# Experts' down products: rows transposed into accumulators 3 and 2, which end each step first, and transposed as each accumulator is evicted

**Profile.** How to read it: one execution, slowest core, us unless ns; L and a number is a source line. 1 busy time by engine, 2 the same in 40 slices (tenths; PEclk the granted TensorE clock), 3 DMA queues, 4 the chain that set the end, 5 groups by cost and what they waited for, 6 DMA issues and landing times.

```text
span 7639.5 us, 143564 instructions
## 1 busy us (share of the span) xinstructions
PE 7329.0 (96%) x45405; PEld 6558.6 (86%) x45406; DVE 5056.8 (66%) x8017; ACT 2895.1 (38%) x4875; POOL 907.8 (12%) x1347
## 2 busy tenths in 40 slices
PE   8958999999999999999999999999999999999998
PEld 5547888888889999888779999988778999999998
DVE  6767766677666665577656665577666766567755
ACT  2324335433443334333443334433343333433343
POOL 2330010100110010100111001100111001010011
PEclk9979999999999999999999999999999999999999
DMA  3333446544664445544564446544564445644465
GB/s 119 110 102 137 163 174 198 179 169 162 205 187 144 145 164 178 165 156 161 186 204 143 155 147 192 168 161 161 174 197 158 149 145 186 188 143 146 154 193 165
DMA packets 684166, 1247.69 MB, mean 163 GB/s; under 512 B 50560, under 2 KB 286480, under 8 KB 683920
## 3 DMA queue, kind: packets, MB, share of 16 engines
q1 hardware_dynamic: 584240, 935.24, 37.3%
q0 software_dynamic: 99680, 310.10, 12.3%
HBM read 841.86 MB, written 405.38 MB: 163 GB/s over the span
## 4 chain that ended last, share of the span: by engine, by line
PE 89%; DVE 1%; issue 1%; ACT 0%; DMA 0%; POOL 0%; DVEq 0%; ACTq 0%; POOLq 0%; SPq 0%
PE pair L1755 58%; PE pair L1788 30%; PE pair L1876 1%; DVE wl L1354 1%; PE pair L1857 0%; DVE sil L1357 0%; ACT wh L1109 0%; DVE xl L1354 0%; DMA raw<-hd 0%; DMA part<-x_rows,id_g 0%; POOL out_x L1993 0%; DVE sums L1623 0%; DVE hid L1357 0%; PE pair L1866 0%; ACT sums L1109 0%
## 5 line engine op out<-in xcount | busy, mean ns | idle before, releaser
L1755 PE MATMUL pair<-xh,wh 128*128 128x272 f32 (+2 forms) x9408 | 2503.0, 320 | 43.3 <-issue 18.0
L1755 PE MATMUL pair<-xh,wl 128*128 128x272 f32 (+2 forms) x9408 | 2503.7, 320 | 5.8 <-issue 5.8
L1755 PE MATMUL pair<-xl,wh 128*128 128x272 f32 (+2 forms) x9408 | 2504.1, 320 | 0.0
L1354 DVE TENSOR_TENSOR wl<-raw,wh 128x512 fp32r<-128x512 f32 (+1 forms) x1875 | 1275.4, 700 | 963.6 <-ACT wh L1109 962.1
L1755 PEld LDWEIGHTS pair<-xh,wh 128*128 128x128 f32 x9408 | 1560.1, 188 | 169.2 <-issue 41.1
L1755 PEld LDWEIGHTS pair<-xh,wl 128*128 128x128 f32 x9408 | 1560.8, 189 | 133.4 <-issue 6.0
L1755 PEld LDWEIGHTS pair<-xl,wh 128*128 128x128 f32 x9408 | 1559.0, 188 | 124.3
L1109 ACT ACTIVATE wh<-raw 128x512 fp32r<-128x512 f32 (+1 forms) x1875 | 1149.1, 636 | 1357.8 <-PE pair L1755 653.4
L1788 PE MATMUL pair<-wl,wh 128*128 128x272 f32 (+2 forms) x4704 | 1257.6, 321 | 0.0
L1788 PE MATMUL pair<-wh,wl 128*128 128x272 f32 (+2 forms) x4704 | 1257.3, 321 | 0.0
L1788 PE MATMUL pair<-wh 128*128 128x272 f32 (+2 forms) x4704 | 1140.7, 325 | 53.8 <-DVE wl L1354 40.1
(11 more groups left out here) (253 smaller groups left out, 5486.8 us busy)
## 6 DMA issues: line engine op xcount, KB each, us to landing
raw<-in_L_ffn_w SPq DMA_DIRECT2D x226, 1024.0 KB, 7.7
raw<-hd SPq DMA_DIRECT2D x720, 272.0 KB, 3.6
hd<-hid SPq DMA_DIRECT2D x112, 1088.0 KB, 4.4
hd<-sil SPq DMA_DIRECT2D x112, 816.0 KB, 6.8
raw<-w2s SPq DMA_DIRECT2D x256, 256.0 KB, 3.2
w2v<-in_L_ffn_w POOLq DMA_DIRECT2D x113, 512.0 KB, 3.6
xg<-in_L_ffn_w POOLq DMA_DIRECT2D x113, 512.0 KB, 4.3
w2s<-w2v POOLq DMA_DIRECT2D x112, 512.0 KB, 5.1
```

Source lines behind the costliest of these rows:

```text
L1354: return V.tensor_tensor(out, a, b, ALU.subtract)
L1755: mm = pe.matmul(to[:, c, 0:hi - lo], entry(w, e)[:, ks], x[:, e, k, lo:hi], start=begin and k == 0 and i == 0, stop=k == KH - 1 and i == ...
```

**Starting point.**

| what | value |
|---|---|
| device time, median of 3 runs | 7640.91 us (7623.68 to 7661.85) |
| span of the profiled execution | 7639.5 us |
| TensorE (PE) busy | 7329.0 us, 96% |
| VectorE (DVE) busy | 5056.8 us, 66% |
| ScalarE (ACT) busy | 2895.1 us, 38% |
| share of TensorE in the chain that ended last | 89% (down products, line 1788: 30%) |
| transposes of results, line 1876 | 576, 69.1 us busy, 40.3 us idle before them |
| transposes of input rows into `pair` from `xg`, line 1857 | 272, 37.4 us busy, 24.4 us idle before them |

**Reference program.**

```python
x = x + xattn(layernorm(x), ctx, W_k, b_k, ln_gamma, ln_beta)
# experts, on layernorm(x): 4096 rows, D = 1024, M = 3584, E = 8
topk_w, topk_idx = jax.lax.top_k(softmax(x_flat @ gate_w), 2)
topk_w = topk_w / jnp.sum(topk_w, axis=-1, keepdims=True)
h = silu(ragged_dot(x_sorted, w1)) * ragged_dot(x_sorted, w3)
out_sort = ragged_dot(h, w2)                  # the down products
out = x + sum over the two experts of topk_w * out_sort
```

**Patch.** Rows are now always turned into the two banks of accumulators 3 and 2 (`turned`), tails into the second bank of accumulator 1. Steps run the accumulators as 3, 2, 1, 0 (`LAST`), the first step of a group of three as 0, 1, 3, 2 (`FIRST`), with the four high x high products of that step in front as before. `turn_back` goes accumulator by accumulator as each is evicted, instead of block of rows by block of rows, and signals all its blocks in its last accumulator's transposes. Reads of turned rows get semaphores of their own (`s_read`, `s_tread`), a pass's first products wait accumulator by accumulator, and TensorE's wait for the tail's copy (`s_tq`) behind `turn_tail` becomes a wait of accumulator 1 on `s_tread`, which ScalarE raises by a small copy behind the tail's copy. Evictions go in the order 3, 2, 1, 0; in pass 0 ScalarE evicts 2 and 0, VectorE 3 and 1.

```diff
+LAST = (3, 2, 1, 0)
+FIRST = (0, 1, 3, 2)
...
+        turned = [pair[3][:, 0, :], pair[3][:, 1, :], pair[2][:, 0, :], pair[2][:, 1, :]]
+        turned_tail = pair[1][:, 1, :]
...
-                    for d in (0, 2):
+                    for d in (2, 0):
                         pass_done(s, p, d)
...
-                copy(tiny[:, :, :], pair[1][:, 1, :].rearrange("p (k c) -> p k c", k=KT)).then_inc(s_tq, 1)
+                copy(tiny[:, :, :], turned_tail.rearrange("p (k c) -> p k c", k=KT)).then_inc(s_tq, 1)
+                act.wait_ge(s_tq, s + 1)
+                copy(free_at_start[:, 13:14], free_at_start[:, 12:13]).then_inc(s_tread, 1)
...
+                def pair_free(d):
+
+                    if d == 0:
+                        pe.wait_ge(s_c11, s * UNITS2 + UNITS2 + 1)
+                        pe.wait_ge(s_acc[0], evicted(s, p - 1))
+                    elif d == 1:
+                        pe.wait_ge(s_c21, s * UNITS2 + UNITS2 + 1)
+                        pe.wait_ge(s_acc[1], evicted(s, p - 1))
+                        pe.wait_ge(s_tread, s * TAIL_BOUNDS + ((p * 11) >> 4) + 1)
+                    else:
+                        for j in ((2, 3) if d == 2 else (0, 1)):
+                            pe.wait_ge(s_read[j], bank_read(s, p - 1))
+
                 t0 = s * STEPS + p * PAIRS
                 with pe.If(i3 == 0):
                     ready(t0)
-                    pe.wait_ge(s_c11, s * UNITS2 + UNITS2 + 1)
-                    pe.wait_ge(s_c12, s * UNITS2 + UNITS2 + 1)
-                    pe.wait_ge(s_c21, s * UNITS2 + UNITS2 + 1)
-                    for d in range(4):
-                        pe.wait_ge(s_acc[d], s * EVENTS + 2 + 2 * p)
+                    for d in FIRST:
+                        pair_free(d)
                         part_of(0, d, wh, wh, begin=True)
...
-                for d in range(4):
-                    pe.wait_ge(s_acc[d], s * EVENTS + 3 + 2 * p)
+                def all_turns(blocks):
+                    for d in LAST:
+                        pe.wait_ge(s_acc[d], evicted(s, p))
+                        if d == LAST[0]:
+                            pe.wait_ge(s_acc[2], evicted(s, p))
+                        if d == LAST[0] and 4 in blocks:
+                            pe.wait_ge(s_acc[1], evicted(s, p))
+                        for j in blocks:
+                            mm = turn(d, j)
+                            if d == LAST[-1]:
+                                mm.then_inc(s_yt, 2 if j == 0 and 4 not in blocks else 1)
...
-                                turn_tail(s_acc[1], s * EVENTS + 4 + 2 * 2, s_xgt, s * 16 + 16)
-                                pe.wait_ge(s_tq, s + 2)
-                                pe.nop()
+                            turn_tail(s_acc[1], evicted(s, 2), s_xgt, s * 16 + 16)
```

More of the change, by code:

```diff
@@ L49 @@
 FORMS = 7
-EVENTS = 2 * EP + 1
+LAST = (3, 2, 1, 0)
+FIRST = (0, 1, 3, 2)
+BOUNDS = EP + 1
+TAIL_BOUNDS = 5
+BACK = sum(1 << p for p in (1, 4, 5, 6))
 TICKS = 2 * PAIRS + 11
@@ L903, in experts @@
         ticks = sb("ticks", [P, 3])
-        free_at_start = sb("free_at_start", [P, 16])
+        free_at_start = sb("free_at_start", [P, 24])
         flat13 = [r.rearrange("p k m -> p (k m)") for r in raw13]
@@ L943, in experts @@
         s_acc = [sem(f"s_acc{d}") for d in range(4)]
+        s_read = [sem(f"s_read{j}") for j in range(4)]
+        s_tread = sem("s_tread")
         s_yv = sem("s_yv")
@@ L992, in experts, with evicted, bank_read, tail_read @@
         block = st.enter_context(nc.Block())
+        def evicted(s, p):
+            return s * EP + p + 2
+        def bank_read(s, p):
+            return s * BOUNDS + p + 3
+        def tail_read(s, k):
+            return s * TAIL_BOUNDS + (2, 4, 5, 6)[k]
         def slot_value(eng, row, s, most):
@@ L1192, in pass_done @@
             def pass_done(s, p, d):
-                act.wait_ge(s_down, s * (STEPS * 4) + 4 * (p * PAIRS + PAIRS - 1) + d + 1 + 8)
+                act.wait_ge(s_down, s * (STEPS * 4) + 4 * (p * PAIRS + PAIRS - 1) + LAST.index(d) + 1 + 8)
             def results_out(s, p, width):
                 def first(cols):
-                    for d in (0, 2):
+                    for d in (2, 0):
                         pass_done(s, p, d)
@@ L1204, in sixth @@
                 def sixth(cols):
-                    for d in range(4):
-                        act.wait_ge(s_yv, s * 4 + d + 1)
+                    for d in LAST:
+                        act.wait_ge(s_yv, s * 4 + LAST.index(d) + 1)
                         copy(in_sbuf(other[d], cols), in_psum(pair[d], cols)).then_inc(s_acc[d], 1)
@@ L1223, in scaled_rows @@
                     act.wait_ge(s_yt, s * 20 + 5 * k + j + 2 + 5)
-                    nc.scalar.activation(ys[k][j], pair[j][:, 0, :], ACT.Copy, scale=wt_s[:, j * 2 + nh:j * 2 + nh + 1]
-                                         ).then_inc(s_acc[j], 1)
+                    nc.scalar.activation(ys[k][j], turned[j], ACT.Copy, scale=wt_s[:, j * 2 + nh:j * 2 + nh + 1]
+                                         ).then_inc(s_read[j], 1)
             def rows_quads(n, to, side, free=None):
@@ L1245, in next_quads, with rows_hi @@
                             act.wait_ge(s_sc, s * 320 + 80)
-                    copy(steady[q], by_k(pair[q][:, 1, :])).then_inc(s_acc[q], 1)
-            def rows_hi(n, c, i, quads, turned=None):
+                    copy(steady[q], by_k(turned[q])).then_inc(s_read[q], 1)
+            def rows_hi(n, c, i, quads, read=None):
                 e, q, ready = X_PARTS[i]
@@ L1252, in rows_hi @@
                     act.wait_ge(s_xsum, n * 4 + ready)
-                elif turned is None:
+                elif read is None:
                     act.wait_ge(s_quad, n * 4 + q + 1)
                 else:
-                    act.wait_ge(s_acc[q], turned)
+                    act.wait_ge(s_read[q], read)
                 copy(xh[:, e, :, c * P:(c + 1) * P], quads[q]).then_inc(s_xhi, 1)
@@ L1275, in down_phase @@
             def down_phase(s, width):
-                base = s * EVENTS + 1
                 def step(t):
@@ L1285, in down_phase @@
                     block = BLOCK_IN.get(p)
-                    turned = base + 2 * (p - 1) + 3
                     for n in range(2, PAIRS):
@@ L1290, in down_phase @@
                             for i in AFTER_HI.get(n, ()):
-                                rows_hi(s * 4 + 4 + block, block, i, steady, turned)
+                                rows_hi(s * 4 + 4 + block, block, i, steady, bank_read(s, p - 1))
                         if p == TAIL_IN:
@@ L1385, in weight_sum, with row_sum @@
                     less(sums[:, 3, :, :], A12, sums[:, 2, :, :]).then_inc(s_sum, 1)
-            def row_sum(n, quads, i, turned=None):
+            def row_sum(n, quads, i, read=None):
                 x11, x21, x12, x22 = quads
                 if i == 0:
-                    if turned is None:
+                    if read is None:
                         dve.wait_ge(s_quad, n * 4 + 4)
@@ L1394, in row_sum @@
                         for q in range(4):
-                            dve.wait_ge(s_acc[q], turned)
+                            dve.wait_ge(s_read[q], read)
                     dve.wait_ge(s_xlo, n * EP + 1)
@@ L1553, in pass_done @@
             def pass_done(s, p, d):
-                dve.wait_ge(s_down, s * (STEPS * 4) + 4 * (p * PAIRS + PAIRS - 1) + d + 1 + 8)
+                dve.wait_ge(s_down, s * (STEPS * 4) + 4 * (p * PAIRS + PAIRS - 1) + LAST.index(d) + 1 + 8)
             def results_out(s, p, width):
-                base = s * EVENTS + 1
                 def evict(cols):
                     if p == 0:
-                        for d in (1, 3):
+                        for d in (3, 1):
                             pass_done(s, p, d)
@@ L1567, in evict @@
                         return
-                    for d in range(4):
+                    for d in LAST:
                         pass_done(s, p, d)
                         if p == 1:
-                            dve.wait_ge(s_acc[d], base + 2)
+                            dve.wait_ge(s_acc[d], evicted(s, 0))
                             dve.wait_ge(s_sst, s * (PAIRS * 16) + PAIRS * 16 + 16)
@@ L1574, in evict @@
                         elif p == 2:
-                            dve.wait_ge(s_acc[d], base + 2)
+                            dve.wait_ge(s_acc[d], evicted(s, 0))
                             to, add = whole[d], whole[d]
                         elif p == 3:
-                            dve.wait_ge(s_acc[d], base + 2 * 2 + 2)
-                            if d == 0:
+                            dve.wait_ge(s_acc[d], evicted(s, 2))
+                            if d == LAST[0]:
                                 dve.wait_ge(s_w2st, s * (PAIRS * 32) + PAIRS * 32)
@@ L1583, in evict @@
                         elif p in (4, 5):
-                            dve.wait_ge(s_acc[d], base + 2 * 3 + 2)
```

(111 more changed lines are left out.)

**Predicted.** The prediction took TensorE, 89% of the chain of waits, as the bound and some 80 us of its gaps as all that could go; 10 + 3 - 6 gave about 7 us, so 7632 us, between 7598 and 7656.

**After the run.** The edit saved 0.57% of the run time.

The changed kernel takes 7596.57 us (median of 4 runs, 7587.3 to 7601.46), the kernel before, run beside it, 7640.11 us (7623.68 to 7661.85). The ratio is 0.9943, 95% interval 0.9925 to 0.9961: 43.5 us, or 0.6%, faster.

A forecast was written before the change was run, and what follows sets the result against it.

The forecast's parts named there:

- the terms of the sum: 10 us gained after the third pass, 3 gained in narrow slots, 6 lost in wide ones: about 7 us.
- The gain after pass 2: After the third pass the sequencer runs ahead of the tail's copy: about 1.2 us in each of 8 slots, 10 us.
- The end of the new wait: After the third pass accumulator 1 waits for the tail's copy and a small extra copy, by estimate until 5621.3.
- some 80 us of waits: Gaps before transposes of evicted results, 26.6 and 13.8 us, and before passes' first products, about 40.1 us, over eight slots.
- Turning results as they are evicted: Where results are turned back: 1.03 us idle goes, most comes back; 0.1 to 0.2 us per pass saved in narrow slots.
- The forecast loss of 0.5 us per pass in wide slots: In the four wide slots, where the tail is read first, about 0.5 us lost on each of three passes.
- The two other gaps: After the fourth pass 0.5 us gained; after the first, where ScalarE evicts before its splits, about the same lost.

**Why the prediction was wrong.**

The prediction held the kernel nearly unchanged, 7632 us with a range from 7598 us; the measured 7596.57 us lies below it. The direction was right, the size was not: the terms of the sum gave 7 us and 43.5 came.

**The main cause** of the gain is that TensorE's sequencer no longer waits for the copy of the tail behind pass 2, but only ahead of the first product of accumulator 1, which needs it. With this wait alone put back, the changed kernel takes 7621.8 us in place of 7596.6; moved alone in the kernel before, it saves 28.0 us, against the 43.5 of the whole change.

**The gain after pass 2 was mis-sized.** The prediction found this place and the mechanism (the sequencer sits in a wait, then needs 2 us to the first product, and may now run ahead), but priced it at 1.2 us a slot, 10 us in all (the two starts that it names, 5622.42 and 5621.3, give 1.1 and 9). Measured were 29.9 us, the gap and the body of the pass behind it together, 3.7 us a slot. Two errors made most of this. The end of the new wait was put too late: accumulator 1 starts 0.05 us after the small copy, 3.95 us after the start of pass 2's last product, where the estimate had 4.75. And the clock was left out: behind the standstill the granted clock fell to half of the full one in pass 3 of all eight slots. With the wait put back and the gap filled by 24 transposes of the identity, the pass started as late as with the wait alone, but the clock stayed at 1.00, and gap and body were 12.1 us shorter; the late start itself was worth 15.6 us. The 2.2 us that are left of the 29.9 come from the rest of the change. TensorE's busy share can't show this, only the granted clock does. The Trainium skill, TensorE: Matmul & The Clock Gate, section "Why this matters for your kernels", warns that idle gaps between bursts of matmuls return the array to half the clock; the trace agrees, with the clock at 0.50 behind 2.65 us of idle time, a shorter gap than those the page warns of.

**The way into pass 0 was left out of the sum.** The change also moves two waits for reads of hidden rows from ahead of the transposes that lead into pass 0 to behind them. The prediction took some 80 us of waits, those before transposes of results and before first products, for all that could go; the wait ahead of these transposes of input rows stood beside them in the waits view of the kernel before, and is gone after the change:

```profile
PE pair L1857 <- DVE hid L1357: 13.6, 8, 1.8
```

Over slots 2 to 8 the stretch into pass 0 shrank by 12.9 us, and with the two waits put back it grew by 13.3. What of this reaches the end is less sure: with the two waits put back the kernel takes 7599.9 us, 3 us more than the changed one by the medians and 11 by the ratios to the kernel before, whose intervals overlap.

**Turning results as they are evicted brings nothing, as was said, but for wide slots the sign was wrong.** The prediction held that most of the idle time before these transposes comes back, since all blocks are signalled at the end and the fourth first product waits for the last read. The idle time fell from 40.4 to 6.9 us and the three gaps between passes by 4.6 us together. Turned block by block instead, the changed kernel has 34.0 us of that idle time again, but these gaps stay as short, and its time is 0.9947 of the kernel before, against 0.9943 with the results turned as evicted. So the 4.6 us come from other parts of the change; from which of them was not tested. The forecast loss of 0.5 us per pass in wide slots didn't come: after pass 1 these slots' gaps are 4.84 us, before 4.88 to 4.90. VectorE's reads were placed too late in the estimate: after pass 1 of a wide slot the last ends 4.44 us after the start of the pass's last product, 0.2 us later than before, and the fourth first product starts at 4.49, where before it started at 4.64 to 4.66.

**The two other gaps** came out near: after pass 3 6.2 us were saved, against 4 forecast; after pass 0 2.0 us lost, against 4.

**What to carry to other kernels.**

A wait in TensorE's sequencer can cost more than the time to its signal: here 1.9 us from the awaited copy's end to the first product, against 0.05 us where the wait stands right ahead of the product, and then a stretch at half clock. Hang such a wait on the one accumulator that needs it, and price a standstill by the granted clock of the stretch behind it too. Taking away idle time ahead of an instruction is no gain until one has followed what waits behind it: 27 us of it could be put back here without a change of the time that shows.

**What the runs showed of the hardware.**

With the wait put back TensorE stood still for 2.51 to 2.79 us ahead of pass 3, and in all eight slots the granted clock fell from 1.00 to 0.50, of the two levels 2.4 and 1.2 GHz the lower; products then started 0.43 us apart, not 0.23. With the gap filled by 2.84 us of transposes of the identity it did not fall, nor behind 0.82 us of idle time. The length of a standstill does not decide alone: behind pass 6 of the first slot TensorE stood still for 2.38 us in three of these kernels, and the clock fell with the tail's wait put back, but neither in the changed kernel nor with the two waits ahead of pass 0 put back.

Twenty-four transposes more in the program, 2.84 us of work a slot, made it 48 us slower than the same kernel without them, and all of that away from them, since pass 3's stretch got shorter: TensorE's waits for "issue" ahead of unit products came to 63.9 us instead of 32.8, and one instruction queue moved 78 packets instead of 42. Why was not tested.
